# Attention stage of a fused two-layer kernel: products with the values in four pieces, and one copy of turned weights moved from ScalarE to VectorE

## The chip, the cores and the metric

The kernel runs on one core of a Trainium2 chip. The metric is the device time of one execution in microseconds, the smaller the better. Before the change it is 1368.27 us, the median of three runs (1367.26 to 1369.26). The engines are TensorE (PE, with its weight loads as PEld), VectorE (DVE), ScalarE (ACT), GpSimd (POOL) and SyncE (SP), which issues most DMAs. They run side by side and wait for one another through semaphores.

## The reference, cut to what matters

Two adaptive-normalization layers, each an attention and a mixture of experts, on an input of 4 batches, 1024 tokens and 128 channels. The change lies in the attention of the second layer, which for each batch computes a dense and a sparse attention and mixes them:

```python
# dense: 16 heads of 8 channels
scores = einsum('bhqd,bhkd->bhqk', q, k) / sqrt(dh)
attn = softmax(scores);  ctx = einsum('bhqk,bhkd->bhqd', attn, v)
# sparse: one head of 64 channels, the best 204 of 1024 keys in a row
QK = einsum('bqr,bkr->bqk', Q, K) / sqrt(R);  aw = softmax(QK)
topv, topi = top_k(aw, kk);  sparse_attn = zeros.at[bi, si, topi].set(topv)
sparse_attn = sparse_attn / (sum(sparse_attn) + 1e-9)
sparse_output = einsum('bqk,bkd->bqd', sparse_attn, V)
fused = sig * (ctx @ out_proj_w.T + out_proj_b) + (1 - sig) * sparse_output
```

All of it is computed in 32 bits. The layers' other parts (normalizations, experts, feed-forward) are stages of their own before and behind this one, and the change doesn't touch them.

## The kernel before, in words

The stage is the function `attend`. It walks through 4 batches of 4 groups, 16 groups in all: batch 0 is written out, batches 1 to 3 are a loop on every engine. A group is 4 dense heads and 2 tiles of 128 rows of the sparse attention. Each engine has its own program in a fixed order, written by hand; semaphores count what is done.

*Dense part.* TensorE makes 32 scores in a group, steps n = 0 to 31 (`score`, L2432). Step n has key tile kt = n // 4, a pair of heads n // 2 % 2 and a half c = n % 2 of the queries. A score is two matmuls (64 rows of the array each) into one of two PSUM buffers, and waits until ScalarE has read that buffer two steps before. ScalarE takes the exponential of each (L2413) into `probs`, which has two slots, one for each other key tile. When the four exponentials of a key tile are there, TensorE multiplies them with the values (`values`, L2449): one product for each half c, 512 columns, four heads side by side in 32 columns of the array each. They stand behind steps n % 4 = 1 and 2, one key tile late, so the last tile's products fall in the next group's steps 1 and 2. All eight key tiles add up in one PSUM tile, `pv_ps`. VectorE then copies it to `pv` (`keep_pv`, L2572), and only then may the next group's first product start.

*Sparse part.* TensorE works on the side, between scores, at the steps of the list `PE_AT` (L2168). All of it shares a single PSUM buffer, `misc`, so each step waits until the one before has been read. In order: the two tiles' sparse scores of this group (L2477); then, for the group before, the turn of the dense result (L2488, two halves), the turn of tile 0's weights (L2497, two halves), tile 0's product with the values (L2506, two halves), and turn and product for tile 1. ScalarE copies each tile's turned weights from `misc` to `w_t` (`keep_turned`, L2390) at the steps of `ACT_AT` (L2169), where it also takes the sparse exponentials (`rows_exp`).

VectorE selects the best keys. In a group it runs: `keep_scores` of tile 0 (L2576), `keep_pv` of the group before, `keep_scores` of tile 1, `start_search` of tile 0 (it needs sums of squares that GpSimd makes from the kept scores, L2340 to L2346), `heads_out` of the group before (it frees `misc`), `start_search` of tile 1, three rounds of `search`, with the sparse output of tile 0 (`keep_out`, L2605) behind the second, `weigh` of tile 0, the output of tile 1, `weigh` of tile 1. The last instruction of `weigh` (L2689) tells TensorE that the weights may be turned.

SP loads the next group's operands as soon as TensorE starts a group, and the sparse queries as soon as the sparse score that used the old ones is done.

Of the kernel before, what the change touches and what calls it, by code (L numbers as in the profile page):

```python
# [17 lines left out]
NT = T // P  # L18
# [2146 lines left out]

PE_AT = (0, 4, 7, 8, 11, 12, 15, 16, 19, 20, 23, 24)  # L2168
ACT_AT = (14, 22, 13, 21)  # L2169
DVE_AT = (1,)  # L2170


def attend(nc, g, f, scratch):
# [6 lines left out]
    STEPS = 4 * NT  # L2180
    PER = GROUPS * STEPS
# [3 lines left out]
    with ExitStack() as ctx:  # L2185
# [75 lines left out]
        def use(b, group, k):  # L2261

            if k < 2:
                return b * (USES * GROUPS) + (USES * group - 4 + k) if not (group == 0 and isinstance(b, int)) else k + 1
            return b * (USES * GROUPS) + (USES * group + 3 + k)
# [16 lines left out]
        with nc.Block() as block:  # L2282
# [97 lines left out]
            @block.scalar  # L2380
            def _(act):

                def rows_exp(b, group, t, first):
                    act.wait_ge(max_ready, (b * GROUPS + group) * 2 + t + 1)
                    if not first:

                        act.wait_ge(misc_made, use(*before(b, group), 3 + 2 * t))
                    act.activation(e[:, t, :], s[:, t, :], ACT.Exp, bias=nmax[:, t : t + 1], accum_out=z[:, t : t + 1]).then_inc(sparse_exp, 1)

                def keep_turned(b, group, t, number):  # L2390
                    act.wait_ge(misc_made, number)
                    act.activation(w_t[:], misc[:].rearrange("p (n c) -> p n c", n=NT), ACT.Copy).then_inc(w_t_ready, 1)

                def body(b, first):
                    for group in range(GROUPS):
                        alone = first and group == 0
                        prev = before(b, group)
                        side = {
                            ACT_AT[0]: lambda: rows_exp(b, group, 0, alone),
                            ACT_AT[1]: lambda: rows_exp(b, group, 1, alone),  # L2400
                        }
                        if not alone:
                            side |= {
                                ACT_AT[2]: lambda: keep_turned(*prev, 0, use(*prev, 3)),
                                ACT_AT[3]: lambda: keep_turned(*prev, 1, use(*prev, 5)),
                            }
                        for n in range(STEPS):
                            kt, pair, c = n // 4, n // 2 % 2, n % 2
                            act.wait_ge(scored, b * PER + group * STEPS + n + 2)
                            if n % 4 == 0:  # L2410

                                after(act, pv_done, b * GROUPS * NT + group * NT + kt - 1)
                            act.activation(  # L2413
                                probs[:, kt % 2, 2 * pair : 2 * pair + 2, c * 512 : c * 512 + 512],
                                scores_ps[n % 2][:].rearrange("p (h t) -> p h t", h=2),
                                ACT.Exp,
                                scale=SCALE1,
                            ).then_inc(exp_done, 1)
                            if n in side:
                                side[n]()  # L2420

                def end(b):
                    for t in range(2):
                        act.wait_ge(last_turned[t], 1)
                        act.activation(last_w_t[t], scores_ps[t][:], ACT.Copy).then_inc(last_kept[t], 1)

                over_batches(act, body, end)

            @block.tensor
            def _(pe):  # L2430
# [15 lines left out]
                        )  # L2446
                    ins.then_inc(scored, 1)

                def values(b, group, kt, c):  # L2449
                    if c == 0:  # L2450
                        pe.wait_ge(exp_done, b * PER + group * STEPS + kt * 4 + 4)
                        if kt == 0:
                            pe.wait_ge(v_staged, b * GROUPS + group + 1)

                            after(pe, pv_kept, b * GROUPS + group)
                    for j in range(4):
                        ins = pe.matmul(  # L2457
                            pv_ps[32 * j : 32 * j + 32, c, :],
                            v_pad[:, group % 2, kt, j, :],
                            probs[:, kt % 2, j, c * 512 : c * 512 + 512],  # L2460
                            start=(kt == 0),
                            stop=(kt == NT - 1),
                        )
                    if c == 1:
                        ins.then_inc(pv_done, 1)

                def free(number):
# [48 lines left out]
                def body(b, first):  # L2516
                    for group in range(GROUPS):
                        prev = before(b, group)
                        alone = first and group == 0
                        side = {PE_AT[0]: lambda: sparse_scores(b, group, 0), PE_AT[1]: lambda: sparse_scores(b, group, 1)}  # L2520
                        if not alone:
                            for part in range(2):
                                side |= {
                                    PE_AT[2 + part]: lambda part=part: turn_out(*prev, use(*prev, 2), part),
                                    PE_AT[4 + part]: lambda part=part: turn_weights(*prev, 0, use(*prev, 3), part),
                                    PE_AT[6 + part]: lambda part=part: sparse_values(*prev, 0, part),
                                    PE_AT[8 + part]: lambda part=part: turn_weights(*prev, 1, use(*prev, 5), part),
                                    PE_AT[10 + part]: lambda part=part: sparse_values(*prev, 1, part),
                                }
                        for n in range(STEPS):  # L2530
                            score(b, group, n)

                            if n % 4 in (1, 2):
                                if n >= 4:
                                    values(b, group, n // 4 - 1, n % 4 - 1)
                                elif not alone:
                                    values(*prev, NT - 1, n % 4 - 1)
                            if n in side:
                                side[n]()

# [14 lines left out]

                def end(b):
                    last_weights(b, 0)
                    values(b, LAST, NT - 1, 0)
                    values(b, LAST, NT - 1, 1)
                    last_weights(b, 1)  # L2560
                    for part in range(2):
                        turn_out(b, LAST, last_use(2), part)
                    for t in range(2):
                        last_sparse(b, t)
# [5 lines left out]
            def _(dve):  # L2570
# [34 lines left out]
                def keep_out(step, b, group, t, number):  # L2605
                    dve.wait_ge(w_ready, b * GROUPS + group + 1)
                    if number is None:
                        dve.wait_ge(last_made[t], 1)
                    else:
                        dve.wait_ge(misc_made, number)  # L2610
                    made = misc if number is not None else scores_ps[t]

                    after(dve, so_stored[t], 16 * (b * GROUPS + group))
                    dve.wait_ge(hb_loaded[group % 2], 16 * (b * 2 + group // 2 + 1))
                    dve.scalar_tensor_tensor(
                        out=so[:, t, :], in0=made[:, 0:C], scalar=w_sum[:, group % 2, t : t + 1], in1=hb[:, group % 2, t, :], op0=ALU.mult, op1=ALU.add
                    ).then_inc(out_ready, 1)
                    if number is not None:
                        dve.wait_ge(out_ready, b * NT + group * 2 + t + 1)

                        dve.sem_inc(misc_used, 2)

                def start_search(step, b, group, t):

# [89 lines left out]
                def body(b, first):  # L2714
                    step = Steps(dve, vec)
                    for group in range(GROUPS):
# [3 lines left out]
                            if prev:  # L2720
                                keep_out(step, *prev, t, use(*prev, 4 + 2 * t))

                        keep_scores(step, b, group, 0)
                        if prev:
                            keep_pv(step, *prev)
                        keep_scores(step, b, group, 1)
                        start_search(step, b, group, 0)
                        if prev:
# [2 lines left out]
                        for k in range(SEARCH - 1):  # L2731
                            search(step, k)
                            if k == DVE_AT[0]:
                                outs(0)
                        weigh(step, b, group, 0)
                        outs(1)
                        weigh(step, b, group, 1)
# [1064 lines left out]
```

## Time and profile before

| | |
|---|---|
| median of three runs | 1368.27 us |
| the profiled execution | 1375.47 us, span 1373.7 us |
| mean granted TensorE clock | 0.946 of full speed |
| the stage of the change | about 476 to 1134 us |
| exponentials of the stage (ScalarE, L2413) | 512 of 1027 ns |
| scores (TensorE, L2440) | 1024 matmuls of 495 ns |
| products with values (TensorE, L2457) | 2048 matmuls of 610 ns, four side by side |
| copies of turned weights (ScalarE, L2392) | 30 of 1020 ns |
| copies of the dense products (VectorE, L2574) | 16 of 1224 ns |

The profile is one execution. Engine times overlap, so their sum is more than the span. A record of a matmul ends when its result has left the array, while the next one is already running; two records of one line and kind that stand together are merged into one row with a count. The idle time in brackets at the end of a row is that of the engine just ahead of it, with what ended it. Loads of weights (PEld) have records of their own.

### The profile page before, as it was taken

Reading aid. Unit: us, or ns where it says so; the run is one execution under the profiler, and the core shown is the slowest. Engines: PE = TensorE matmul, PEld = TensorE weight load, DVE = VectorE, ACT = ScalarE, POOL = GpSimd, SP = SyncE. Lnnn points to the kernel's source line nnn. Section 1 sums busy time; section 2 is a strip of 40 time slices with the busy share of each in tenths; the row PEclk is TensorE's granted clock in tenths of the full one; section 3 lists DMA queues with packets and bytes.
Section 4 is the critical chain, followed back from the end, with each engine's and each line's share of the span. In section 5 each row is a group of like instructions: output and inputs, shape, how many; then the busy total and the mean of one; then the engine's idle time right before and its main releaser. Section 6 shows DMA issues by size and latency. Waiting matters only on the chain. (4 is left out here: it accounts for less than half of the span.)

```text
span 1373.7 us, 26566 instructions
## 1 busy us (share of the span) xinstructions
PE 1217.3 (89%) x8185; PEld 756.9 (55%) x8186; DVE 981.5 (71%) x2622; ACT 913.5 (67%) x1319; POOL 529.1 (39%) x588
## 2 busy tenths in 40 slices
PE   6999859999986589999999989998999988999880
PEld 3877759998953224333334433333433347779870
DVE  5655367677677579888889878888888885885332
ACT  4565623433355389888888878898888865766630
POOL 5436756466467232222201222211222200077774
PEclk8999969999988799999999999999999998999995
DMA  8900013333336622222111222211122006023433
GB/s 257 266 22 24 27 56 101 103 84 82 92 108 221 162 40 38 43 42 44 32 32 33 40 44 42 39 32 34 33 44 42 9 7 187 3 72 91 117 95 85
DMA packets 114786, 100.42 MB, mean 73 GB/s; under 512 B 10882, under 2 KB 99424, under 8 KB 114656
## 3 DMA queue, kind: packets, MB, share of 16 engines
q1 hardware_dynamic: 101256, 78.64, 24.0%
q0 software_dynamic: 8192, 16.79, 4.4%
q10 hardware_dynamic: 5208, 3.43, 1.0%
q8 instruction: 61, 1.00, 0.3%
q14 instruction: 69, 0.57, 0.2%
HBM read 54.51 MB, written 44.30 MB: 72 GB/s over the span
## 5 line engine op out<-in xcount | busy, mean ns | idle before, releaser
L2413 ACT ACTIVATE probs<-scores_ps 128x1024 f32<-128x1024 f32 x512 | 507.6, 1027 | 82.1 <-PE scores_ps L2440 77.7
L2440 PE MATMUL scores_ps<-q_pack,k_pack 64*128 64x512 f32 x1024 | 247.3, 495 | 41.0 <-ACT probs L2413 20.7
L2457 PE MATMUL pv_ps<-probs,v_pad 128*32 128x512 f32 x2048 | 275.3, 610 | 0.0
L2440 PEld LDWEIGHTS scores_ps<-q_pack,k_pack 64*128 64x128 f32 x1024 | 96.6, 185 | 314.9 <-issue 168.1
L2340 POOL TENSOR_TENSOR squares<-sparse_scores 128x512 f32<-128x512 f32 x32 | 41.0, 1281 | 473.4 <-DVE sparse_scores L2578 473.3
L1391 ACT ACTIVATE hidden_experts<-pre_experts 128x512 f32<-128x512 f32 x94 | 59.3, 631 | 112.1 <-DVE pre_experts L1325 81.2
L2650 DVE TENSOR_SCALAR_CACHE_REDUCE junk<-sparse_scores,at 128x1024 f32<-128x1024 f32 x96 | 122.8, 1279 | 3.4
L1413 PE MATMUL up_ps_experts<-x_t_experts,up_weights_now_experts 128*128 128x128 f32 x752 | 105.7, 285 | 5.8 <-DVE up_weights_now_experts L1320 4.8
L1413 PEld LDWEIGHTS up_ps_experts<-x_t_experts,up_weights_now_experts 128*128 128x128 f32 x752 | 93.6, 196 | 11.1 <-DVE up_weights_now_experts L1320 8.4
L1420 PE MATMUL down_ps_experts<-weights_t,hidden_experts 128*128 x736 | 97.5, 276 | 0.0
L3210 POOL DMA_INDIRECT expert_rows_dram<-expert_input_tail,send_to_tail x64 | 61.8, 966 | 82.1 <-DVE send_to_tail L3352 62.9
L1420 PEld LDWEIGHTS down_ps_experts<-weights_t,hidden_experts 128*128 128x128 f32 x736 | 90.0, 193 | 0.0
L1325 DVE TENSOR_TENSOR pre_experts<-up_ps_experts,weights_t 128x512 f32<-128x512 f32 x94 | 64.4, 685 | 21.9 <-PE up_ps_experts L1413 21.8
L153 POOL DMA_INDIRECT expert_rows_dram<-expert_input,pick x64 | 62.9, 982 | 40.9 <-DVE y_rows_experts L1334 29.3
L2457 PEld LDWEIGHTS pv_ps<-probs,v_pad 128*32 128x32 f32 x2048 | 40.6, 108 | 65.2 <-issue 61.9
L3222 POOL DMA_INDIRECT picked_tail<-expert_rows_dram,pick_from_tail x64 | 60.8, 950 | 22.8 <-issue 22.2
L2506 PE MATMUL misc_ps<-sparse_v,sparse_w_t 128*128 (+1 forms) x480 | 69.5, 288 | 0.0
L3527 ACT ACTIVATE hidden_tail<-up_ps_tail,weights_t 128x160 f32<-128x160 f32 x128 | 41.8, 394 | 39.0 <-PE up_ps_tail L3672 29.9
L2506 PEld LDWEIGHTS misc_ps<-sparse_v,sparse_w_t 128*128 128x128 f32 x480 | 58.1, 191 | 14.4 <-issue 14.4
L1320 DVE COPY up_weights_now_experts<-weights_t 128x512 f32 x96 | 57.8, 605 | 1.9 <-PEq L74 1.9
L2578 DVE TENSOR_SCALAR_CACHE_REDUCE sparse_scores<-misc_ps 128x1024 f32<-128x1024 f32 x32 | 39.2, 1224 | 27.6 <-PE misc_ps L2477 27.5
L1334 DVE TENSOR_TENSOR y_rows_experts<-down_ps_experts,down_bias 128x128 f32<-128x128 f32 x92 | 26.6, 289 | 35.5 <-SPq L1279 31.2
(406 smaller groups left out, 2363.2 us busy)
## 6 DMA issues: line engine op xcount, KB each, us to landing
q_pack<-q_pieces_dram SPq DMA_DIRECT2D x120, 64.0 KB
k_pack<-k_pieces_dram SPq DMA_DIRECT2D x120, 64.0 KB
expert_rows_dram<-zeros SPq DMA_DIRECT2D x1, 6400.0 KB, 22.3
x_rows_experts<-expert_rows_dram SPq DMA_DIRECT2D x25, 256.0 KB
expert_rows_dram<-y_rows_experts SPq DMA_DIRECT2D x46, 128.0 KB, 1.8
q_pieces_dram<-q_pieces_prep SPq DMA_DIRECT2D x8, 512.0 KB, 3.9
k_pieces_dram<-k_pieces_prep SPq DMA_DIRECT2D x8, 512.0 KB, 4.3
expert_rows_dram<-zeros SPq DMA_DIRECT2D x1, 2560.0 KB, 17.4
```

What stands on the lines that cost most here:

```text
L153: pool.indirect_dma_start(self.rows, bass.IndirectOffsetOnAxis(ap=g.pick0[:, b, k, n : n + 1], axis=0), self.h[:, b * NT + n, :], None).th ...
L1325: dve.tensor_tensor(pre[:, k % 2], up_ps[k % 2][:], up_bias(e).unsqueeze(2).to_broadcast([P, FC, P]), ALU.add).then_inc(pre_ready, 1)
L1391: act.activation(hidden[:, k % 2], pre[:, k % 2], ACT.Gelu).then_inc(hidden_ready, 1)
L1413: ins = pe.matmul(up_ps[k % 2][:, c, :], up_now[:, k % UNROLL, c, :], x_t[:, k % UNROLL, :], start=True, stop=True)
L1420: ins = pe.matmul(down_ps[k % 2][:, 0:C], hidden[:, k % 2, c, :], down_w(e, c), start=(c == 0), stop=(c == FC - 1))
L2413: act.activation(probs[:, kt % 2, 2 * pair : 2 * pair + 2, c * 512 : c * 512 + 512], scores_ps[n % 2][:].rearrange("p (h t) -> p h t", h=2 ...
L2440: ins = pe.matmul(scores_ps[n % 2][:, head * 512 : head * 512 + 512], k_pack[group % 2][rows, pair, kt * P : kt * P + P].bitcast(F32R), q_ ...
L2457: ins = pe.matmul(pv_ps[32 * j : 32 * j + 32, c, :], v_pad[:, group % 2, kt, j, :], probs[:, kt % 2, j, c * 512 : c * 512 + 512], start=(k ...
L2506: ins = pe.matmul(misc[:, 0:C], w_t[:, n, :], f.sparse_v[:, bass.ds(b * NT + n, 1), :].rearrange("p n c -> p (n c)"), start=(n == 0), stop ...
L2650: step(dve.tensor_scalar(junk[:], s[:, t, :], at[:, t : t + 1], None, ALU.is_ge, ALU.add, accum_out=count[:, t : t + 1]))
L3210: pool.indirect_dma_start(expert_rows.rows, bass.IndirectOffsetOnAxis(ap=send_to[:, b, k, n : n + 1], axis=0), n3[:, b % 3, n, :], None).t ...
L3222: pool.indirect_dma_start(picked[:, b % 3, k, n, :], None, expert_rows.rows[0 : B * SLOTS, :], bass.IndirectOffsetOnAxis(ap=pick_from[:, b ...
```

## The change

It does two things.

The product with the values is cut into pieces. From step 4 on, every step has one piece of 256 columns behind its score: steps 0 and 1 of a key tile's four take the two pieces of the first half of the queries, steps 2 and 3 those of the second. The last key tile's two products keep their 512 columns, and move to steps 0 and 1 of the next group. The first half needs only three of the tile's four exponentials. The start flag of the accumulation is set on the first piece alone. All side steps of TensorE move by one or two: the sparse scores from 0 and 4 to 2 and 5, and the rest by one, each behind its step's piece. ScalarE's side steps move by one.

The second copy of turned weights (tile 1's) moves from ScalarE to VectorE, where it stands behind the third round of `search`, ahead of `weigh` of tile 0. And VectorE's `keep_pv` now comes ahead of `keep_scores` of tile 0.

```diff
-PE_AT = (0, 4, 7, 8, 11, 12, 15, 16, 19, 20, 23, 24)
-ACT_AT = (14, 22, 13, 21)
+PE_AT = (2, 5, 8, 9, 12, 13, 16, 17, 20, 21, 24, 25)
+ACT_AT = (15, 23, 14)
...
                                 ACT_AT[2]: lambda: keep_turned(*prev, 0, use(*prev, 3)),
-                                ACT_AT[3]: lambda: keep_turned(*prev, 1, use(*prev, 5)),
...
-                def values(b, group, kt, c):
-                    if c == 0:
-                        pe.wait_ge(exp_done, b * PER + group * STEPS + kt * 4 + 4)
-                        if kt == 0:
+                def values(b, group, kt, c, at, wide):
+                    if at == 0:
+                        pe.wait_ge(exp_done, b * PER + group * STEPS + kt * 4 + 3 + c)
+                        if kt == 0 and c == 0:
                             pe.wait_ge(v_staged, b * GROUPS + group + 1)
                             after(pe, pv_kept, b * GROUPS + group)
                     for j in range(4):
                         ins = pe.matmul(
-                            pv_ps[32 * j : 32 * j + 32, c, :],
+                            pv_ps[32 * j : 32 * j + 32, c, at : at + wide],
                             v_pad[:, group % 2, kt, j, :],
-                            probs[:, kt % 2, j, c * 512 : c * 512 + 512],
-                            start=(kt == 0),
-                            stop=(kt == NT - 1),
+                            probs[:, kt % 2, j, c * 512 + at : c * 512 + at + wide],
+                            start=(kt == 0 and at == 0),
+                            stop=(kt == NT - 1 and at + wide == 512),
                         )
-                    if c == 1:
+                    if c == 1 and at + wide == 512:
                         ins.then_inc(pv_done, 1)
...
-                            if n % 4 in (1, 2):
-                                if n >= 4:
-                                    values(b, group, n // 4 - 1, n % 4 - 1)
-                                elif not alone:
-                                    values(*prev, NT - 1, n % 4 - 1)
+                            if n >= 4:
+                                values(b, group, n // 4 - 1, n % 4 // 2, n % 2 * 256, 256)
+                            elif not alone and n < 2:
+                                values(*prev, NT - 1, n, 0, 512)
...
+                def keep_turned(b, group, number):
+                    dve.wait_ge(misc_made, number)
+                    dve.tensor_copy(w_t[:], misc[:].rearrange("p (n c) -> p n c", n=NT)).then_inc(w_t_ready, 1)
...
-                        keep_scores(step, b, group, 0)
                         if prev:
                             keep_pv(step, *prev)
+                        keep_scores(step, b, group, 0)
                         keep_scores(step, b, group, 1)
                         start_search(step, b, group, 0)
...
                             search(step, k)
                             if k == DVE_AT[0]:
                                 outs(0)
+                        if prev:
+                            keep_turned(*prev, use(*prev, 5))
                         weigh(step, b, group, 0)
```

## Rows read from the trace of the kernel before

**Rows 1.** The page, part 1: busy time and share of the span by engine.
```profile
PE 1217.3 (89%) x8185; PEld 756.9 (55%) x8186; DVE 981.5 (71%) x2622; ACT 913.5 (67%) x1319; POOL 529.1 (39%) x588
```

**Rows 2.** Windows view, four undisturbed groups: busy PE, PEld, DVE, ACT, POOL, granted clock, DMA.
```profile
521.00:680.00 159.00, 155.29 (x1028) 62.13 (x1025) 138.39 (x321) 141.85 (x152) 33.81 (x40) 1.00 0.24 38
```

**Rows 3.** Waits, 560 to 1130 us: total us, times, longest.
```profile
ACT probs L2413 <- PE scores_ps L2440: 66.3, 172, 2.4
PE scores_ps L2440 <- ACT probs L2413: 12.5, 14, 0.9
DVE pv L2574 <- PE pv_ps L2457: 21.1, 14, 2.3
```

**Rows 4.** Timeline of VectorE: start, length; three successive copies of the dense products.
```profile
759.36 1.22 DVE L2574 COPY pv<-pv_ps 128x1024 f32<-128x1024 f32 x1 [1.42 <-PE pv_ps L2457]
803.43 1.23 DVE L2574 COPY pv<-pv_ps 128x1024 f32<-128x1024 f32 x1 [1.84 <-PE pv_ps L2457]
843.23 1.23 DVE L2574 COPY pv<-pv_ps 128x1024 f32<-128x1024 f32 x1 [1.43 <-PE pv_ps L2457]
```

**Rows 5.** Timeline of TensorE in one group.
```profile
838.61 0.73 PE L2440 MATMUL scores_ps<-q_pack,k_pack 64*128 64x512 f32 x4
839.18 1.03 PE L2477 MATMUL misc_ps<-sparse_keys_now,sparse_q_tile 64*128 64x512 f32 x4
...
862.20 1.06 PE L2457 MATMUL pv_ps<-probs,v_pad 128*32 128x512 f32 x8
863.20 0.49 PE L2440 MATMUL scores_ps<-q_pack,k_pack 64*128 64x512 f32 x2
863.62 0.66 PE L2497 MATMUL misc_ps<-ident,sparse_exp 128*128 128x128 f32 x4
864.21 0.50 PE L2440 MATMUL scores_ps<-q_pack,k_pack 64*128 64x512 f32 x2
...
870.02 1.16 PE L2506 MATMUL misc_ps<-sparse_v,sparse_w_t 128*128 x8
871.11 0.49 PE L2440 MATMUL scores_ps<-q_pack,k_pack 64*128 64x512 f32 x2
...
875.57 0.50 PE L2440 MATMUL scores_ps<-q_pack,k_pack 64*128 64x512 f32 x2 [0.89 <-ACT probs L2413]
```

**Rows 6.** Timeline of TensorE and VectorE at the end of the stage.
```profile
1122.55 1.06 PE L2545 MATMUL scores_ps<-ident,sparse_exp 128*128 128x128 f32 x8 [0.57 <-DVE w_sum L2689]
1123.54 1.92 PE L2457 MATMUL pv_ps<-probs,v_pad 128*32 128x512 f32 x16
1125.39 1.09 PE L2545 MATMUL scores_ps<-ident,sparse_exp 128*128 128x128 f32 x8
1127.35 1.06 PE L2488 MATMUL misc_ps<-ident,pv 128*128 128x128 f32 x8 [0.87 <-DVE pv L2574]
...
1125.98 1.22 DVE L2574 COPY pv<-pv_ps 128x1024 f32<-128x1024 f32 x1
```

**Rows 7.** Timeline of ScalarE: a copy of turned weights.
```profile
866.70 1.02 ACT L2392 ACTIVATE sparse_w_t<-misc_ps 128x1024 f32<-128x1024 f32 x1
```

**Rows 8.** Timeline of VectorE in the stage's first two groups.
```profile
489.65 0.29 DVE L2627 TENSOR_SCALAR_CACHE_REDUCE summed_squares<-squares 128x128 f32<-128x128 f32 x1 [4.66 <-POOL squares L2346]
...
519.39 1.20 DVE L2578 TENSOR_SCALAR_CACHE_REDUCE sparse_scores<-misc_ps 128x1024 f32<-128x1024 f32 x1
...
524.47 0.28 DVE L2627 TENSOR_SCALAR_CACHE_REDUCE summed_squares<-squares 128x128 f32<-128x128 f32 x1 [0.79 <-POOL squares L2346]
...
530.02 0.16 DVE L2603 SCALAR_TENSOR_TENSOR doubt<-worst,doubt 128x1 f32<-128x1 f32 x1 [0.15 <-DVE worst L2599]
...
538.53 0.35 DVE L2615 SCALAR_TENSOR_TENSOR sparse_out_tile<-misc_ps,w_sum,src_tile 128x128 f32<-128x128 f32 x1
...
542.06 0.17 DVE L2658 TENSOR_SCALAR rank<-count 128x2 f32<-128x2 f32 x1
...
556.61 0.17 DVE L2689 RECIPROCAL w_sum<-w_sum 128x2 f32<-128x2 f32 x1
```

More of the change, by code:

```diff
@@ L2557, in end @@
                     last_weights(b, 0)
-                    values(b, LAST, NT - 1, 0)
-                    values(b, LAST, NT - 1, 1)
+                    values(b, LAST, NT - 1, 0, 0, 512)
+                    values(b, LAST, NT - 1, 1, 0, 512)
                     last_weights(b, 1)
```

## The prediction

> **What bounds the kernel now.** I began with the engines' busy shares: TensorE is highest with 89% of the whole span [rows 1]. Shares over the span mix many stages, so I went to the stage that the diff touches. In four of its groups TensorE is busy for 155.3 of 159 us, ScalarE for 141.9 and VectorE for 138.4, at a granted clock of 1.00, the 2.4 GHz level [rows 2]. The waits say who is late. ScalarE stood 66.3 us in 172 places for scores, TensorE 12.5 us in 14 places for ScalarE; VectorE stood 21.1 us for the dense products [rows 3]. So TensorE sets the pace and ScalarE, though nearly full, follows it. VectorE's copies of the dense products give the period: 39.80 us for a group, and 44.07 us, 4.3 more, where the loop over the batches turns back, twice in the stage [rows 4].
>
> TensorE's timeline shows where those 39.8 us go [rows 5]. I read the distance from one block's start to the next, since neighbouring records overlap.
> - A product of 512 columns (eight matmuls: four heads, two passes) takes 1.00 (862.20 to 863.20); sixteen make 15.9.
> - A score takes 0.42 ahead of other work (863.20 to 863.62). Two in a row take 0.57 (838.61 to 839.18). One pair per group ends with the 0.89 wait for ScalarE at 875.57 and costs about 1.6. With 26 single scores at 0.425, two pairs at 0.57 and this one, the scores make 13.8.
> - Half a turn takes 0.59 (863.62 to 864.21), half a sparse product 1.09 (870.02 to 871.11), a sparse score about 1.05 (its length is 1.03). Six, four and two of them make 3.5, 4.4 and 2.1, together 10.0.
>
> The sum is 39.7, the period measured. TensorE has almost no gap left but that 0.89.
>
> **The change part by part.** *The pieces.* In each group 14 of the 16 products become 28 of 256 columns. No row has such a piece. Its ends are half a product, 0.50, and a whole one, 1.00. What can be halved is the columns' part. At the end of the stage eight transposes take 0.99 [rows 6], four take 0.59 [rows 5]: 128 columns cost 0.10, so 512 columns cost 0.40 in each of two passes, 0.80 in all, and 0.2 is fixed. At the 2.4 GHz level two cycles a column would be 0.427 a pass, with 0.15 fixed. Halving the columns saves 0.40 to 0.43, so a piece takes 0.57 to 0.60. I take 0.58, near the lower end. Two pieces then cost 1.16 in place of 1.00: 14 times 0.16, 2.2 us more TensorE work in a group.
>
> The same rows show who pays a fixed part. Two products in a row take 1.85 (1123.54 to 1125.39) in place of 2.00: the part is paid where the kind of block changes, not between equals. And the second one, ahead of transposes, keeps nearly all of it: one whole block less the columns of the other leaves little to gain by putting a turn behind a piece. I credit 0.02 at each of 11 such places, 0.2.
>
> The Trainium skill (TensorEngine Tiling, Key Properties) says that a change of tiling mode drains the engine; by that rule every piece pays it in full, and it speaks against this change. It would put a piece behind every score, between 64-row scores and 128-row turns, at the upper part of my 0.57 to 0.60.
>
> *The scores.* Before, 28 of 32 scores had something behind them; after, 31 do. Only scores 3 and 4 stay a pair. The scores make 31 at 0.425 and one at 0.34, 13.5. The sparse score at step 2 follows a single score, that at step 5 a piece; each may lose a loading of up to 0.1 that the pair hid. The 0.89 wait at step 29 goes, since a score with its piece takes 1.0, over ScalarE's pitch of about 0.9. In its place score 5 can wait some 0.3 for ScalarE: scores 3 and 4 are close together, and from a score's start to the one that may overwrite it are 1.6, the length of that old pair with its wait.
>
> TensorE's sum after: 28 × 0.58 = 16.2, two whole products 2.0, scores 13.5, sides 10.0, plus 0.3 for score 5, less 0.2: 41.8 against 39.8.
>
> *The copy taken from ScalarE.* It frees 1.02 per group there [rows 7], which is worth nothing: ScalarE was waiting for TensorE already.
>
> *The copy given to VectorE.* The copy of the dense products has the same shape, source and engine: 1.22 [rows 4]. What matters is where it stands. VectorE now waits, after the third search, for the second turn at steps 20 and 21; behind that wait are both weighings, the second sparse output, and the next group's copies. TensorE waits for them in turn. That closes a loop through both engines:
> 1. The dense products are copied, and TensorE may start the next group's first piece at step 4. TensorE started 0.15 after such a copy (1125.98 + 1.22 to 1127.35 [rows 6]).
> 2. TensorE runs steps 4 to 21: 18 pieces 10.4, 17 scores 7.2, and sides 6.8 (a sparse score, six half turns, two halves of a sparse product), less 0.2: 24.2.
> 3. VectorE reacts, 0.1, and copies the turned weights, 1.2.
> 4. VectorE weighs: 542.06 to 556.78, 14.7 where it waits for nobody [rows 8].
> 5. VectorE copies the dense products, 1.2, and goes on, 0.1.
>
> The loop is 41.9, at TensorE's own sum, so I take a period of 41.9. The loop is only right if VectorE gets to the copy before TensorE does. The group where VectorE waited for nothing but squares shows it [rows 8]: from the copy of the sparse scores at 519.39 to the end of the third search at 542.06 are 22.7, and TensorE takes 24.35. So VectorE stands about 1.6 for the turned weights; that is the new wait. GpSimd's squares come 5.1 after the scores' copy (519.39 to 524.47) and will be waited for in every group, now that the dense copy stands ahead of it; the 1.6 covers that.
>
> The first sparse score moves to step 2. SP's next loads of sparse queries, which wait for the sparse scores, come 1 to 3 us later and have most of a 40 us group to land. Turning the dense result at steps 8 and 9, the first weights at 12 and 13: the buffer is freed 10.6 after the scores' copy (519.39 to 530.02), TensorE asks for it after about 10.9. That just fits; a miss adds tenths. The second half of the sparse product at step 24 comes about 0.7 after VectorE's copy.
>
> *The ends.* In the stage's first group VectorE is held by the squares (4.66 at 489.65 [rows 8]), so its end at 519.4 stays although TensorE gets through its unburdened pieces faster. One loop later is 561.3, now 556.8: 4.5 later. After that 14 groups at 41.9 − 39.8 = 2.1 make 29.4. The loop turns cost 4.3 as before. At the end TensorE already waits for VectorE's last weights (0.57 [rows 6]), and all that follows moves with them. The sum is +34 on the profiled execution's 1375.5 us, 1409.5. That execution stands 0.5% over the median of the runs, 1368.3; by that ratio I predict 1402.
>
> **The rivals.**
> *VectorE is the bound (chance 0.14).* If a block's weights came in while the block before runs, pieces and the turns behind them would lose their fixed part, and TensorE's sum would fall to about 39. Then VectorE's chain counts: 1.3 for the dense copy, 37.4 for its undisturbed group (519.39 to 556.78) and 1.2 for the added copy, 39.9. That is 3 us in the second group and 14 × 0.1: +4 to +5, 1373. Two products in a row speak for it, their 1.85 in place of 2.00; the 0.99 and 0.59 of blocks between scores speak against it. The Trainium skill (TensorE: Matmul & The Clock Gate, Step-by-step) says that the loading of weights is pulled ahead of running matmuls where their rows don't conflict or the background buffer takes them; by that rule the turns behind pieces would start early. The alternation of scores and products agrees only where the mode stays the same.
>
> *Dearer pieces (0.12).* A pass of half the columns may be too short to hide the loading for the second pass. At 0.66 a piece the 18 in the loop add 1.4: a period of 43.3, 6 and 14 × 3.5 make +55, 1423. Against it: the loading of 32 columns is small in a product whose fixed part is 0.2 in all.
>
> *Faster (0.08).* A piece costs just half, 0.50 or under, so TensorE's sum is 39.2, and VectorE keeps under it because an evener pace spares it the 0.79 wait for squares of the undisturbed group. Then the second group ends 2 us later, 14 groups save 0.6 each: −6.5, 1362. It decides at 0.51 a piece. The even spread speaks for it, ScalarE's 66.3 us of waits too; the fixed part of 0.15 to 0.2 speaks against it.
>
> **How the numbers follow.** The forecast, 1402, has 0.66, with 1390 to 1412 of its own: half a us in the period either way, most of it from 0.57 or 0.60 and the fit at step 12. The range from 1370 to 1420 takes in VectorE's bound and leaves out the faster case and a part of the dearest. Under 0.2%, 2.7 us, no change can be told. Slower by more: the forecast, the dear pieces and 0.09 of VectorE's case, 0.87. Within: 0.05 of VectorE's case. Faster: 0.08.
>
> **What would show it.** Pieces start 0.57 to 0.60 ahead of the next score. The copies of the dense products stand about 41.9 apart. VectorE's copy of the turned weights waits 1 to 2 us for TensorE, its first squares 0.5 to 1; TensorE waits up to half a us for the dense copy at step 4. ScalarE waits more in total than before. I am wrong if pieces take 0.50, if turns behind pieces start at once, or if VectorE comes to its new copy after the turn.

## The result, and the profile after

The changed kernel is slower: 1413.39 us (median of 8 runs, 1410.76 to 1419.34) against 1368.12 us, a ratio of 1.0333 with an interval of 1.0315 to 1.0351. The profiled execution took 1412.91 us (span 1411.2) where that of before took 1375.47, 37.4 more. The prediction, 1402 in a range of 1370 to 1420, had the direction and the ordinary group's period right; it was 11 us short, and its turns of the loop were wrong.

First the rows that answer to [rows 1 to 4]. The page's busy times by engine:

```profile
PE 1256.5 (89%) x9977; PEld 791.1 (56%) x9978; DVE 999.6 (71%) x2637; ACT 909.2 (64%) x1304; POOL 529.9 (38%) x588
```

Four ordinary groups in the windows view: span, then busy time and instructions of PE, PEld, DVE, ACT and POOL, granted clock, DMA share and GB/s.

```profile
603.00:770.00 167.00, 164.79 (x1476) 70.77 (x1472) 143.98 (x324) 140.28 (x149) 32.15 (x38) 1.00 0.22 36
```

The waits from 560 to 1170 us: who waits for what, us in total, times, and the longest wait in us.

```profile
ACT probs L2412 <- PE scores_ps L2439: 104.5, 162, 3.3
DVE sparse_w_t L2623 <- PE misc_ps L2496: 17.9, 14, 1.5
PE pv_ps L2456 <- DVE pv L2572: 8.5, 14, 2.6
```

VectorE's copies of the dense products, their lines now L2572, in the timeline (start, duration, and in brackets the idle time ahead with what ended it):

```profile
770.01 1.23 DVE L2572 COPY pv<-pv_ps 128x1024 f32<-128x1024 f32 x1
...
818.08 1.23 DVE L2572 COPY pv<-pv_ps 128x1024 f32<-128x1024 f32 x1 [6.27 <-issue]
...
861.22 1.23 DVE L2572 COPY pv<-pv_ps 128x1024 f32<-128x1024 f32 x1
...
903.09 1.23 DVE L2572 COPY pv<-pv_ps 128x1024 f32<-128x1024 f32 x1
...
944.85 1.22 DVE L2572 COPY pv<-pv_ps 128x1024 f32<-128x1024 f32 x1
```

TensorE is as full as it was (164.8 of 167 us), and ScalarE waits for it longer, 104.5 us. The ordinary group takes 41.8 (903.09 to 944.85) where it took 39.8. Two new waits stand there: VectorE for the turned weights, 14 times, and TensorE for the copy of the dense products, 14 times. The copy at 818.08 is another matter: VectorE stood 6.27 us ahead of it for nothing that the profile shows; that is the loop's turn, and 770.01 to 818.08 is 48.1 where [rows 4] show 44.07. In the kernel before, the first rows of TensorE and VectorE behind the same turn are these:

```profile
797.63 0.50 PE L2440 MATMUL scores_ps<-q_pack,k_pack 64*128 64x512 f32 x2 [2.61 <-issue]
...
800.05 1.23 DVE L2578 TENSOR_SCALAR_CACHE_REDUCE sparse_scores<-misc_ps 128x1024 f32<-128x1024 f32 x1 [4.13 <-PE misc_ps L2477]
```

There VectorE's stand of 4.13 was ended by TensorE; its own jump was over by then.

TensorE's timeline of an ordinary group answers to [rows 5]:

```profile
904.46 0.64 PE L2456 MATMUL pv_ps<-probs,v_pad 128*32 128x256 f32 x8 [0.36 <-DVE pv L2572]
905.03 0.50 PE L2439 MATMUL scores_ps<-q_pack,k_pack 64*128 64x512 f32 x2
...
908.90 0.49 PE L2439 MATMUL scores_ps<-q_pack,k_pack 64*128 64x512 f32 x2
909.32 0.64 PE L2456 MATMUL pv_ps<-probs,v_pad 128*32 128x256 f32 x8
909.89 0.66 PE L2487 MATMUL misc_ps<-ident,pv 128*128 128x128 f32 x4
910.48 0.50 PE L2439 MATMUL scores_ps<-q_pack,k_pack 64*128 64x512 f32 x2
...
915.26 0.66 PE L2496 MATMUL misc_ps<-ident,sparse_exp 128*128 128x128 f32 x4 [0.15 <-DVEq L2599]
```

The ends of matmul records are modelled, so I read from start to start: a piece takes 0.57, ahead of a score (904.46 to 905.03) as ahead of a turn (909.32 to 909.89). The 0.36 at step 4 is TensorE waiting for the dense copy, the 0.15 at step 12 its wait for the shared buffer. And VectorE in that group:

```profile
928.86 1.23 DVE L2623 COPY sparse_w_t<-misc_ps 128x1024 f32<-128x1024 f32 x1 [1.28 <-PE misc_ps L2496]
...
944.74 0.17 DVE L2691 RECIPROCAL w_sum<-w_sum 128x2 f32<-128x2 f32 x1
```

The loop can be read off: copy at 903.09, first piece at 904.46, turned weights at 928.86 after 1.28 of waiting, VectorE's end at 944.91, next copy at 944.85.

The 37.4 us lie in the stage. By VectorE's ends of groups (the L2691 rows, L2689 before), the second group's end comes 4.7 later (the stage began 1.5 earlier in this execution, so the group itself took 6.2 more: 43.48 in place of 37.30), twelve ordinary groups take 41.74 on average in place of 39.88, 22.4 in all, and the two with a loop turn take 49.45 and 49.98 in place of 43.53 and 43.59, 12.3 in all. Together 39.4; all else outside varies by some 2 us the other way.

### The profile page after: what moved, and what is told of

Its sections match the earlier page's. It is cut to its first block and busy times, and to the rows that moved or that the text cites. A ratio compares the mean times of both kernels' runs of the same rounds, so it can differ in the third digit from the quotient of the medians.

```text
span 1411.2 us, 30156 instructions
## 1 busy us (share of the span) xinstructions
PE 1256.5 (89%) x9977; PEld 791.1 (56%) x9978; DVE 999.6 (71%) x2637; ACT 909.2 (64%) x1304; POOL 529.9 (38%) x588
## 5 line engine op out<-in xcount | busy, mean ns | idle before, releaser
L2412 ACT ACTIVATE probs<-scores_ps 128x1024 f32<-128x1024 f32 x512 | 514.9, 1025 | 123.2 <-PE scores_ps L2439 118.9
L2456 PE MATMUL pv_ps<-probs,v_pad 128*32 128x256 f32 (+1 forms) x3840 | 326.1, 412 | 13.0 <-DVE pv L2572 13.0
L2439 PE MATMUL scores_ps<-q_pack,k_pack 64*128 64x512 f32 x1024 | 268.4, 521 | 23.1 <-PEq L74 14.7
L2456 PEld LDWEIGHTS pv_ps<-probs,v_pad 128*32 128x32 f32 x3840 | 76.6, 108 | 138.1 <-issue 125.8
L3531 ACT ACTIVATE hidden_tail<-up_ps_tail,weights_t 128x160 f32<-128x160 f32 x128 | 41.7, 394 | 35.6 <-PE up_ps_tail L3676 29.5
```

What stands on the lines that cost most here:

```text
L2412: act.activation(probs[:, kt % 2, 2 * pair : 2 * pair + 2, c * 512 : c * 512 + 512], scores_ps[n % 2][:].rearrange("p (h t) -> p h t", h=2 ...
L2439: ins = pe.matmul(scores_ps[n % 2][:, head * 512 : head * 512 + 512], k_pack[group % 2][rows, pair, kt * P : kt * P + P].bitcast(F32R), q_ ...
L2456: ins = pe.matmul(pv_ps[32 * j : 32 * j + 32, c, at : at + wide], v_pad[:, group % 2, kt, j, :], probs[:, kt % 2, j, c * 512 + at : c * 51 ...
```

## The experiments

Theory A is that of the prediction: every change of the kind of block costs TensorE a fixed part, VectorE's new copy closes a loop that adds a little, and, seen after the result, VectorE's lateness makes the loop turns dear. The rivals blame VectorE's copy alone, the number of matmuls, or ScalarE's score buffers.

**1. Pieces only.** The second copy goes back to ScalarE; the moved side steps and VectorE's order stay as changed.

```diff
-ACT_AT = (15, 23, 14)
+ACT_AT = (15, 23, 14, 22)
...
+                                ACT_AT[3]: lambda: keep_turned(*prev, 1, use(*prev, 5)),
...
-                            keep_turned(*prev, use(*prev, 5))
```

> The changed kernel with the second copy of turned weights back on ScalarE (behind step 22); pieces, side steps and VectorE's order as changed. Theory A (TensorE's fixed cost at each change of block kind is the larger part, the loop through VectorE and its late arrival at the loop's turns the rest): TensorE's sum alone sets the period, 41.3 to 41.6 us, VectorE no longer waits for turned weights, the loop turns cost 4.3 again instead of 7.7, and the ratio to the kernel before is 1.015 to 1.021. Rival B (the copy on VectorE is what costs): period back at 39.8, ratio 1.000 to 1.005. Rival C (VectorE's copy costs nothing): ratio 1.031 to 1.035, as the whole change.

Measured: 1399.47 us, ratio 1.0198 (1.0181 to 1.0215). VectorE's ends and dense copies of two groups:

```profile
855.24 0.17 DVE L2692 RECIPROCAL w_sum<-w_sum 128x2 f32<-128x2 f32 x1
856.37 1.23 DVE L2573 COPY pv<-pv_ps 128x1024 f32<-128x1024 f32 x1 [0.97 <-PE pv_ps L2457]
...
896.49 0.17 DVE L2692 RECIPROCAL w_sum<-w_sum 128x2 f32<-128x2 f32 x1
897.63 1.23 DVE L2573 COPY pv<-pv_ps 128x1024 f32<-128x1024 f32 x1 [0.97 <-PE pv_ps L2457]
```

The period is 41.26, and VectorE waits 0.97 for TensorE ahead of the copy: TensorE's sum alone. So of the 2.0 us that a group lost, 1.5 are the pieces', with the side steps moved for them, and 0.5 the loop's; the two waits of 0.36 and 0.15 above are that 0.5. (Fourteen pairs of pieces at 0.57 in place of products at 1.00 make 2.0; the rest came back among the scores, where the wait of 0.89 in [rows 5] is gone.) B and C both fall. The groups with a turn of the loop took 46.65 and 46.56, some 5.3 over the period: above the 4.3 expected, below the 7.7 and 8.2 of the whole change.

**2. The copy only.** The kernel before, its products and side steps untouched.

```diff
-ACT_AT = (14, 22, 13, 21)
+ACT_AT = (14, 22, 13)
...
+                        if prev:
+                            keep_turned(*prev, use(*prev, 5))
                         weigh(step, b, group, 0)
```

> The kernel before with only the copy of tile 1's turned weights moved to VectorE, behind the third round of search; products of 512 columns, side steps and VectorE's order as before. Theory A: VectorE then waits about 1.1 us for the turned weights, ends its group 2.4 later, but the dense products' copy still starts where it did, so the period stays 39.8; the loop turns and the end of the stage cost a few us: ratio 1.000 to 1.005. Rival B (the copy on VectorE is what costs): period 41 or more, ratio 1.02 to 1.035.

Measured: 1377.1 us, ratio 1.0054 (1.0035 to 1.0072), just above what A expected.

```profile
842.63 1.22 DVE L2573 COPY pv<-pv_ps 128x1024 f32<-128x1024 f32 x1
...
864.74 1.23 DVE L2624 COPY sparse_w_t<-misc_ps 128x1024 f32<-128x1024 f32 x1 [0.26 <-PE misc_ps L2496]
...
882.43 1.23 DVE L2573 COPY pv<-pv_ps 128x1024 f32<-128x1024 f32 x1 [0.16 <-PE pv_ps L2456]
```

The period is 39.80: the copy fits into VectorE's slack, and it waits 0.26, not 1.1. What it costs is at the edges. The groups with a turn took 46.57 and 45.03 (43.5 before), and VectorE's last end comes later. ScalarE's saved 1.02 us brought nothing.

**3. Cut, in place.** Each product as two pieces in a row, where the product stood.

```diff
+                    for at in (0, 256):
                         for j in range(4):
...
-                            pv_ps[32 * j : 32 * j + 32, c, :],
+                                pv_ps[32 * j : 32 * j + 32, c, at : at + 256],
```

> The kernel before with every product of 512 columns made as two pieces of 256, one right behind the other at the product's place: twice the matmuls, no more changes of block kind. Theory A (the fixed cost is paid where the kind of block changes): a product stays at 1.00 to 1.03 from its start to the next score, period 39.8 to 40.3, ratio 1.000 to 1.010. Rival D (the fixed cost is paid by each piece, for its loads and starts): 1.14 a product, 16 of them 2.3 us a group, period 42, ratio 1.025 to 1.035.

Measured: 1372.81 us, ratio 1.0016 (1.0002 to 1.003). TensorE's timeline:

```profile
861.10 1.07 PE L2458 MATMUL pv_ps<-probs,v_pad 128*32 128x256 f32 x16
862.10 0.50 PE L2440 MATMUL scores_ps<-q_pack,k_pack 64*128 64x512 f32 x2
862.53 1.07 PE L2458 MATMUL pv_ps<-probs,v_pad 128*32 128x256 f32 x16
863.53 0.50 PE L2440 MATMUL scores_ps<-q_pack,k_pack 64*128 64x512 f32 x2
```

Sixteen matmuls in place of eight still take 1.00 from start to score. This tells the theories apart most cleanly: twice the matmuls cost nothing beside one another and 0.14 for each pair once a score stands between them, so D falls here. The rule of the Trainium skill (TensorEngine Tiling, Key Properties) that a change of tiling mode drains the engine agrees: the price hangs on what stands between, not on the pieces. Whether it is such a drain or a load of weights that is not hidden, no run here tells apart.

**4. Joined products.** Fewer changes of kind: both products of a key tile in a row, both halves of each side step too.

```diff
-PE_AT = (0, 4, 7, 8, 11, 12, 15, 16, 19, 20, 23, 24)
-ACT_AT = (14, 22, 13, 21)
+PE_AT = (0, 4, 7, 7, 11, 11, 15, 15, 19, 19, 23, 23)
+ACT_AT = (14, 22, 12, 20)
...
-                            if n % 4 in (1, 2):
+                            if n % 4 == 1:
+                                for c in range(2):
```

> The kernel before with fewer changes of block kind: both products of a key tile stand together behind step n % 4 = 1, and both halves of each side step together (steps 7, 11, 15, 19, 23; ScalarE's copies behind steps 12 and 20). Theory A: two products in a row 1.85, score pairs 0.57, TensorE's sum falls to about 34 us a group; the next bound is VectorE's chain at 37.4 plus its waits, 37.6 to 38.6; ratio 0.970 to 0.982. Rival D: no fixed cost is saved and ScalarE waits longer behind the long blocks, period 40 to 42, ratio 1.00 to 1.03.

Measured: 1397.66 us, ratio 1.0185 (1.0167 to 1.0203). A missed: the time lies in D's range, and of D's two halves one came true. The fixed part is saved, against D, but ScalarE waits longer behind the long blocks. TensorE's timeline:

```profile
851.40 1.92 PE L2457 MATMUL pv_ps<-probs,v_pad 128*32 128x512 f32 x16
853.25 0.73 PE L2440 MATMUL scores_ps<-q_pack,k_pack 64*128 64x512 f32 x4
854.87 0.50 PE L2440 MATMUL scores_ps<-q_pack,k_pack 64*128 64x512 f32 x2 [0.88 <-ACT probs L2413]
855.78 0.49 PE L2440 MATMUL scores_ps<-q_pack,k_pack 64*128 64x512 f32 x2 [0.41 <-ACT probs L2413]
856.20 1.93 PE L2457 MATMUL pv_ps<-probs,v_pad 128*32 128x512 f32 x16
```

ScalarE's, beside it:

```profile
853.79 3.77 ACT L2413 ACTIVATE probs<-scores_ps 128x1024 f32<-128x1024 f32 x4 [1.04 <-PE scores_ps L2440]
```

The two products do take 1.85 (851.40 to 853.25), so the fixed part is saved. But scores have two buffers: while TensorE runs 1.85 without a score, ScalarE empties both and stands 1.04, and then TensorE stands 0.88 and 0.41 for ScalarE. The period is 41.2. With two score buffers, a block of 1.85 without a score is too long here; the blocks of 1.0 in the sixth run are not.

**5. The changed kernel, VectorE written out.** Only VectorE's program has no jump.

```diff
-                over_batches(dve, body, end)
+                for b in range(B):
+                    body(b, b == 0)
+                end(B - 1)
```

> The changed kernel with VectorE's program of the stage written out over all four batches, so that VectorE alone has no jump back; the other engines keep their loops. Theory A (at the two turns VectorE comes 5 us behind TensorE, its own jump of 6.3 us is no longer hidden by TensorE's, TensorE stands 2.6 for the dense copy and its clock falls): the two long groups fall from 49.5 and 50.0 to 45.5 to 47, the others stay at 41.8, ratio to the kernel before 1.026 to 1.030. Rival E (the turns are dear because of the pieces on TensorE, as the 46.6 of the run with pieces only suggests, or because of SP's loads): the long groups stay above 48.5, ratio 1.031 to 1.035.

Measured: 1398.73 us, ratio 1.022 (1.0194 to 1.0245), below what A expected. VectorE's timeline at the first turn of this kernel:

```profile
809.40 0.17 DVE L2691 RECIPROCAL w_sum<-w_sum 128x2 f32<-128x2 f32 x1
812.91 1.23 DVE L2572 COPY pv<-pv_ps 128x1024 f32<-128x1024 f32 x1 [3.35 <-PE pv_ps L2456]
...
855.13 0.17 DVE L2691 RECIPROCAL w_sum<-w_sum 128x2 f32<-128x2 f32 x1
```

TensorE's timeline at the same turn of the changed kernel:

```profile
810.37 0.62 PE L2439 MATMUL scores_ps<-q_pack,k_pack 64*128 64x512 f32 x2 [2.50 <-issue]
...
819.45 0.64 PE L2456 MATMUL pv_ps<-probs,v_pad 128*32 128x256 f32 x8 [2.61 <-DVE pv L2572]
```

And the stretch behind that stand in its windows view, columns as above:

```profile
820.90:824.20 3.30, 3.30 (x18) 1.04 (x14) 0.93 (x1) 1.20 (x2) 3.06 (x4) 0.50 0.10 20
```

Without its own jump VectorE waits for TensorE again, 3.35, and the turn's group takes 45.73 and 44.65 in place of 49.45 and 49.98. With it, TensorE is back from its jump at 810.37 and then stands 2.61 for VectorE's copy, to 819.45; from 820.90 to 824.20 the granted clock was 0.50, the 1.2 GHz level. That is the second such stretch of this turn: the clock was 0.50 from 811.0 to 814.0 too, behind TensorE's own jump, as it was in the kernel before from 798.5 to 801.5, so the 4.3 of a turn there already holds one. E falls. The ordinary groups came down as well, from 41.77 to 41.4, the level that the written-out first batch has in the changed kernel too; that was not expected, and why it is so was not found. It accounts for 4 us.

**6. Joined turns.** The kernel before, with only each turn's two halves in one step. The blocks stay short.

```diff
-PE_AT = (0, 4, 7, 8, 11, 12, 15, 16, 19, 20, 23, 24)
+PE_AT = (0, 4, 8, 8, 12, 12, 15, 16, 20, 20, 23, 24)
```

> The kernel before with the two halves of each turn in one step (8, 12 and 20), the halves of the sparse products and the 512-column products where they were: three changes of block kind less in each direction in a group. Theory A: a turn's two halves with their two scores take 1.69 in place of 2.02, three of them 1.0 us, ScalarE is not starved since the block is only 1.0 long; period 38.8, ratio 0.986 to 0.991. Rival F (score pairs must wait for ScalarE's two buffers, as in the run with joined products): period 39.8 or more, ratio 0.999 to 1.005.

Measured: 1356.75 us, ratio 0.9905 (0.9874 to 0.9936). TensorE's timeline:

```profile
853.79 0.73 PE L2440 MATMUL scores_ps<-q_pack,k_pack 64*128 64x512 f32 x4
854.44 1.09 PE L2497 MATMUL misc_ps<-ident,sparse_exp 128*128 128x128 f32 x8
855.47 0.51 PE L2440 MATMUL scores_ps<-q_pack,k_pack 64*128 64x512 f32 x2
```

VectorE's dense copies, one period apart:

```profile
834.54 1.23 DVE L2577 COPY pv<-pv_ps 128x1024 f32<-128x1024 f32 x1 [1.39 <-PE pv_ps L2457]
...
873.26 1.23 DVE L2577 COPY pv<-pv_ps 128x1024 f32<-128x1024 f32 x1 [1.31 <-PE pv_ps L2457]
```

Two scores and a whole turn take 1.68 (853.79 to 855.47) in place of 2.02, and the period is 38.72. This is the opposite of the change under study, on turns in place of products, and it gains what A priced; F falls.

**7 and 8. Straight programs.** All engines' batches written out, with joined turns and without.

```diff
-            body(0, True)
-            with eng.Fori(1, B) as b:
-                body(b, False)
+            for b in range(B):
+                body(b, b == 0)
```

> The same with joined turns, and the four batches written out on every engine. Theory A: the period of the joined turns and no turns of a loop, 2 x 4.3 less: ratio 0.980 to 0.985. Rival G (longer programs must be loaded, and straight code brings no gain): as with the loop.

> The kernel before with the four batches written out on every engine. Theory A: all groups at 39.8, the two turns' 4.3 each gone, 8.6 us: ratio 0.992 to 0.995. Rival G (longer programs must be loaded, and straight code brings no gain): ratio 0.998 to 1.003.

Measured: 1342.84 us, ratio 0.9813 (0.9785 to 0.9842), with joined turns; 1361.98 us, ratio 0.9937 (0.9911 to 0.9963), without. Every group then takes 38.8 and 39.8, and no turn is left to see: G falls. The seventh beats both kernels: 1.9% under the one before, 5% under the changed one.

## Why the prediction held, and where it missed

- *What bounds the kernel.* TensorE, as the runs with pieces only, cut in place and joined turns show by their periods: 41.26, 39.9 and 38.7, with VectorE waiting for TensorE's products in each (0.97, 1.44 and 1.31 ahead of its copy).
- *The piece.* 0.58 was taken from a column's price, 0.57 measured. Its fixed part is that of a change of block kind: shown by the third run.
- *Turns behind pieces.* The credit of 0.02 didn't come: 0.57 ahead of a turn as ahead of a score. What the Trainium skill says of weights pulled ahead (TensorE: Matmul & The Clock Gate, Step-by-step) showed only between equal blocks: in the fourth run the second product's loads begin at 851.85, 0.45 behind the first product's start, while a turn's loads in the changed kernel begin with the turn itself (909.89).
- *The sparse scores* were mis-sized: 1.05 was not their length but the wait of the score behind them for ScalarE's buffer (at 840.23 before, its load of weights had waited 0.85 for ScalarE). In the run with pieces only the next score starts 0.46 behind one (897.83 to 898.29); most of the saved time came back as the wait of score 4, since scores 2 and 4 stay 1.6 apart. TensorE's sum was 41.26, not 41.8; the pieces' 0.57 and score 5, which waited under 0.1 in place of 0.3, have their part in that.
- *The loop through VectorE.* 41.9 predicted (its five terms as listed add up to 41.7), 41.8 measured, with its waits where they were put: 1.28 for the turned weights (1.6 said), 0.36 at step 4, and the fit at step 12 missed by 0.15.
- *The second group.* Its end came 4.7 later, 4.5 said, and that is luck. The stage's first score came 1.5 earlier (474.42 against 475.88), and the group took 43.48, not one loop of 41.9: TensorE stood 4.46 for the first dense copy, to 519.27, and the granted clock was 0.50 from 517.5 to 523.5, a fall that the prediction had at nothing.
- *The copy taken from ScalarE* was worth nothing, as said; ScalarE waits more.
- *The loop turns are the step that failed.* They "cost 4.3 as before" in the prediction, and were 7.7 and 8.2 over the ordinary period. Of the stage's 39.4 us, it had 25.2 for twelve ordinary groups, where 22.4 came, and 4.2 for the two with a turn, where 12.3 came. By its own loop VectorE ends a group some 4 us behind TensorE (811.82 against 807.88), and it didn't ask what that does where both engines jump: side by side the jumps hide one another, one after the other they don't. The fifth run shows VectorE's own jump as the cause: without it the turns were 4.3 and 3.3 over the period. How long that jump takes varies, and not by its lateness alone: where TensorE had not ended it, VectorE's stand at a turn was 6.27 and 6.89 in the changed kernel, 6.50 with pieces only, 6.81 and 5.27 with the copy only, 5.49 with joined turns and 4.66 with the products cut in place, while the 4.13 of the kernel before is the most that its jump can have taken. What sets its length is open.
- *From the profile to the median.* The sum of 34 was 37.4 in the profiled executions and 45.3 in the medians. The execution profiled before stood 7.2 over its median, the one after 0.5 under; the prediction carried the first ratio over. Where those 7 us lie was not found; no other execution of the kernel before has a trace.
- *Rivals.* VectorE as the bound and a faster kernel fell with the measured 0.57; dearer pieces fell too, though the time came near the range's upper part by another way.

## What to carry to other kernels

Price a block on TensorE as a fixed part for each change of kind plus its columns, and cut only where equals stay together; spreading work evenly between two kinds of block buys the fixed part again for each piece. Taking work off an engine that already waits for another buys nothing, so first ask who waits for whom. Where engines run the same loop, one that lags shows at the turns, where its jump is no longer hidden.

## What the runs showed of the hardware

- Equal blocks in a row share their fixed part: sixteen matmuls of 256 columns took the 1.00 us of eight of 512.
- A turn of the loop cost 4.3 us in the kernel before, where VectorE ends 0.9 us behind TensorE (795.92 against 795.01), and up to 8.2 in the changed one, where it ends 4 us behind; code written out over the batches cost nothing visible, and took 0.4 us off an ordinary group of the changed kernel, where VectorE is in the loop that sets the time (41.77 to 41.4), and nothing off one of the kernel before.
- The granted clock fell to 0.50 behind TensorE's stands at a turn: in the kernel before once, from 798.5 to 801.5, behind its jump (a stand of 2.61); in the changed one twice, from 811.0 to 814.0 behind its jump (2.50) and from 820.90 to 824.20 behind its wait for VectorE's copy (2.61). The second time adds to the price of a turn.
